# Last layer: key and value steps moved within the slots, tanh in pairs, token shift folded into the weights, centring by product

### What is the reference?

```python
def attention_layer(x, norm_w, Wq, Wkv, Wo, q_gamma, k_gamma):     # b 4, n 512, 16 heads of 64
    x = rmsnorm(x) * norm_w
    q, (k, v) = x @ Wq, split(x @ Wkv)
    q, k = (t / max(norm(t), 1e-12) * (g + 1) * 8 for t, g in ((q, q_gamma), (k, k_gamma)))   # per head
    sim = tanh(q @ k.T / 50) * 50 / 8                              # every query sees every key
    return (softmax(sim) @ v) @ Wo

def last_feed_forward(x, W_r, W_k, W_v, mu_r, mu_k):
    x_prev = x shifted by one token (a zero in front)
    r = sigmoid((mu_r * x + (1 - mu_r) * x_prev) @ W_r.T)
    k = (mu_k * x + (1 - mu_k) * x_prev) @ W_k.T
    return r * (square(relu(k)) @ W_v.T)

x = layernorm(x + mixer(x))                    # a linear scan over the tokens
x = layernorm(x + six_layers(x))               # each: windowed attention with rotary, then a gated feed-forward
x = layernorm(x + attention_layer(x, ...))
x = layernorm(x + last_feed_forward(x, ...))   # (4, 512, 128)
```

### What does the change do?

Four things are done. In slots 24 to 28 the key products, norms and their companions on ScalarE and VectorE stand at other places in each engine's order; a few steps of all slots change places too (the deviation behind the square of chunk 2, the order of GpSimd's head steps). In the attention ScalarE takes two units' tanh and then their two exponentials, where it took tanh of one unit and the exponential of the unit before. The last pair's totals are inverted by a logarithm and an exponential on ScalarE, not by a reciprocal on VectorE. In the last stage the centring is a product with the centring matrix (identity less 1/128), squared out of PSUM by ScalarE; the mix with the token before is folded into weights scaled ahead (`last_w`), so each mixed step is two accumulating products; and the gated result is centred by accumulating two products.

```diff
+        last_w = key_squares[:, :, :].rearrange("p g (k n) -> p (g k) n", n=P)
...
+                            claim("s0", S["total_logged"], 1)
                         pe.wait_ge(S["e_done"], PARTS - TILES + quarter + 1)
                         for z in range(2):
                             last = nc.tensor.matmul(bank["s0"][E * z:E * z + E, 0:QUERIES], ones[:, :], weights1[:, quarter, z, :],
...
+                    def center(h):
+                        part = half_columns(0, h)
+                        pe.wait_ge(S["c_mixed"], h + 1)
+                        f = claim(("f1", "o")[h], S["c_normed"], h + 1)
+                        nc.tensor.matmul(f[:, 0:part.stop - part.start], center_w[:, :], L["c_mix"][:, part], start=True, stop=True).then_inc(S["ln_mean"], 1)
+                    def variance(k, h):
+                        n, part = 2 * TILES + 2 * k + h + 1, half_columns(k, h)
+                        pe.wait_ge(S["ln_sq"], n)
+                        f = claim((("g0", "g2"), ("f1", "o"))[k][h], S["ln_logged"], n)
+                        nc.tensor.matmul(f[:, 0:part.stop - part.start], mean_w[:, :], L["c_sq"][:, part], start=True, stop=True).then_inc(S["ln_var"], 1)
+                    def mixed_step(name, which, h, read):
+                        part = half_columns(1, h)
+                        pe.wait_ge(S["c_normed"], h + 1)
+                        if h == 0:
+                            pe.wait_ge(S["shift_done"], 6)
                         f = claim(name, *read)
+                        nc.tensor.matmul(f[:, 0:P], last_w[:, 2 * which, :], L["c_x"][:, part.start + 1:part.stop + 1], start=True, stop=False)
+                        nc.tensor.matmul(f[:, 0:P], last_w[:, 2 * which + 1, :], L["c_x"][:, part], start=False, stop=True).then_inc(S["f_mm"], 1)
+                    def value_step(h):
+                        part = half_columns(1, h)
+                        pe.wait_ge(S["kk_done"], 1 + 2 * h + 1)
+                        f = claim(("f1", "o")[h], S["y_done"], 1 + h)
+                        nc.tensor.matmul(f[:, 0:P], last_w[:, 4, :], L["kk"][:, part], start=True, stop=True).then_inc(S["f_mm"], 1)
+                    def center_now(h):
+                        part = half_columns(1, h)
+                        f = claim(("g0", "g2")[h], S["c_normed"], 3 + h)
+                        nc.tensor.matmul(f[:, 0:P], center_w[:, :], L["c_x"][:, part.start + 1:part.stop + 1], start=True, stop=False)
+                    def center_gated(h):
+                        pe.wait_ge(S["y_done"], 1 + h)
+                        nc.tensor.matmul(bank[("g0", "g2")[h]][:, 0:P], center_w[:, :], L["y2"][:, half_columns(1, h)], start=False, stop=True).then_inc(S["ln_mean"], 1)
+                    center(0)
+                    center(1)
+                    variance(0, 0)
+                    variance(0, 1)
                     for h in range(2):
+                        mixed_step(("g1", "s0")[h], 1, h, (S["kk_done"], 1 + 2 * h))
+                        mixed_step(("f0", "s1")[h], 0, h, (S["gate1_done"], 1 + h))
+                    center_now(0)
+                    value_step(0)
+                    center_now(1)
+                    value_step(1)
+                    center_gated(0)
+                    center_gated(1)
+                    variance(1, 0)
+                    variance(1, 1)
...
@@ -631,6 +657,7 @@
                     at(variance, p - 3)
                     at(project, p, 3)
                     at(weigh, p - 2, 0)
+                    in_last(key_products, p - 5, 0)
                     at(weigh, p - 2, 1)
                     at(gates, p - 3)
                     at(turn, p - 1, 0)
@@ -638,16 +665,15 @@
                     in_last(key_center, p - 4)
                     at(project, p, 0)
                     at(project, p, 1)
+                    in_last(key_products, p - 5, 1)
                     at(values_of, p - 3)
                     in_last(key_variance, p - 4)
-                    in_last(key_products, p - 5, 0)
                     in_last(value_products, p - 5, 0)
-                    in_last(key_products, p - 5, 1)
+                    in_last(key_norms2, p - 5, 0)
                     in_last(value_products, p - 5, 1)
-                    in_last(key_norms2, p - 5, 0)
-                    in_last(key_norms2, p - 5, 1)
                     at(score, p - 1, 0)
                     at(score, p - 1, 1)
+                    in_last(key_norms2, p - 5, 1)
                     at(turn_output, p - 2, 0)
                     at(turn_output, p - 2, 1)
                     at(project, p, 4)
...
-                    for u in range(PARTS + 1):
-                        if u < PARTS:
-                            clamp(u)
-                        if u:
-                            exponents1(u - 1)
+                    for u in range(0, PARTS, 2):
+                        clamp(u)
+                        clamp(u + 1)
+                        exponents1(u)
+                        exponents1(u + 1)
 
...
@@ -852,6 +883,14 @@
                         inverse_root(part, bank[(("g0", "g2"), ("f1", "o"))[k][h]][:, 0:part.shape[-1]], EPS_LN, (S["ln_logged"], n), S["ln_rstd"])
                     table(LOG_EXP)
+                    r = L[f"r_total{(PAIRS - 1) % 2}"]
+                    act.wait_ge(S["tot_done"], PAIRS)
+                    act.wait_ge(S["o1_kept"], PAIRS - 2)
+                    nc.scalar.activation(r, bank["s0"][:, 0:QUERIES], ACT.Ln).then_inc(S["total_logged"], 1)
+                    act.wait_ge(S["total_logged"], 1)
+                    nc.scalar.activation(r, r, ACT.Exp, scale=-1.0).then_inc(S["total_logged"], 1)
+                    square(0, 0)
+                    square(0, 1)
                     deviation(0, 0)
                     deviation(0, 1)
                     table(TANH_EXP)
@@ -861,6 +900,8 @@
                         part = L["r_gate"][:, half_columns(1, h)]
                         nc.scalar.activation(part, bank[("f0", "s1")[h]][:, 0:part.shape[-1]], ACT.Tanh, scale=0.5).then_inc(S["gate1_done"], 1)
                     table(LOG_EXP)
+                    square(1, 0)
+                    square(1, 1)
                     deviation(1, 0)
                     deviation(1, 1)
...
@@ -885,12 +926,12 @@
                     at(square_centered, p - 3)
                     at(keep_probs, p - 2, 1)
                     at(inverse_norms, p - 1, 0)
+                    at(square_chunk, p, 2)
                     at(deviation, p - 3)
-                    at(square_chunk, p, 2)
                     split_next(p, 2)
-                    split_next(p - 1, 5)
                     at(square_chunk, p, 3)
                     at(gelu, p - 3)
+                    split_next(p - 1, 5)
                     at(keep_turned, p - 1, 0)
                     at(square_chunk, p, 0)
                     split_next(p, 0)
@@ -898,15 +939,15 @@
                     at(keep_turned, p - 1, 1)
                     in_last(square_centered_keys, p - 4)
                     at(square_chunk, p, 1)
+                    in_last(square_keys, p - 5, 0)
                     at(table_for_roots, p - 3)
                     in_last(key_roots, p - 4)
-                    in_last(square_keys, p - 5, 0)
                     in_last(square_keys, p - 5, 1)
                     in_last(keep_values1, p - 5, 0)
                     in_last(invert_key_norms, p - 5, 0)
+                    at(inverse_norms, p, 1)
                     in_last(keep_values1, p - 5, 1)
                     in_last(invert_key_norms, p - 5, 1)
-                    at(inverse_norms, p, 1)
                     split_next(p, 1)
                     at(keep_output, p - 2, 0)
                     split_next(p, 3)
...
                     dve.wait_ge(S["ln_sq"], TILES + t + 1)
+                    if t:
+                        dve.wait_ge(S["a_normed"], t)
+                        dve.wait_ge(S["a_scaled"], t)
...
@@ -1144,77 +1188,65 @@
                     for h in range(2):
                         blend(1, h, normal, L["y_sel"], L["c_past"], (S["a_normed"], TILES))
 
+                def scale_last_weights():
+
+                    dve.wait_ge(S["gamma_done"], 3)
+                    dve.wait_ge(S["n_norm2"], 2 * TILES)
+                    dve.wait_ge(D["last"], 16 * TAIL_PIECES)
+                    src = lambda k: tail[:, DEPTH % 2, PAIRS * C + k * C:PAIRS * C + (k + 1) * C]
+                    for k in range(2):
+                        nc.vector.tensor_scalar(last_w[:, 2 * k, :], src(k), col(COL_L1 + 1 + k), None, ALU.mult).then_inc(S["shift_done"], 1)
+                        nc.vector.tensor_scalar(last_w[:, 2 * k + 1, :], src(k), rest[:, k:k + 1], None, ALU.mult).then_inc(S["shift_done"], 1)
+                    nc.vector.tensor_scalar(last_w[:, 4, :], src(2), 0.5, None, ALU.mult).then_inc(S["shift_done"], 1)
+
                 def attention1():
                     for pair in range(PAIRS):
```

(83 more changed lines are left out.)

### What did one profiled run look like?

How to read it: one execution, slowest core, us unless ns; L and a number is a source line. 1 busy time by engine, 2 the same in 40 slices (tenths; PEclk the granted TensorE clock), 3 DMA queues, 4 the chain that set the end, 5 groups by cost and what they waited for, 6 DMA issues and landing times.

```text
span 553.0 us, 19027 instructions; the slowest of 8 cores (548.0 to 553.0 us)
## 1 busy us (share of the span) xinstructions
PE 492.5 (89%) x7468; PEld 404.8 (73%) x7468; DVE 425.5 (77%) x734; ACT 422.5 (76%) x904; POOL 310.1 (56%) x292
## 2 busy tenths in 40 slices
PE   4468899999999999899899999989997979878885
PEld 1346787988899888799788988878986857534444
DVE  3589899999999999999999989988996433323345
ACT  2345798888998898788888879978885664897864
POOL 5477588566876668756777648956550000045520
PEclk9999999999999999999999999999999997999996
DMA  7945511444334434333345432344321000000000
GB/s 164 233 123 132 129 39 49 127 135 105 82 100 121 112 101 120 111 98 104 80 119 145 112 85 73 102 140 136 91 70 51 2 2 0 1 1 1 1 0 11
DMA packets 28279, 47.08 MB, mean 85 GB/s; under 512 B 5152, under 2 KB 7072, under 8 KB 28192
## 3 DMA queue, kind: packets, MB, share of 16 engines
q1 hardware_dynamic: 28192, 45.87, 31.3%
HBM read 20.29 MB, written 0.13 MB: 37 GB/s over the span
## 4 chain that ended last, share of the span: by engine, by line
PE 74%; DVE 9%; issue 7%; ACT 6%; DMA 2%; SPq 1%; DVEq 0%; ACTq 0%
PE ps_s L396 7%; PE ps_f L414 7%; PE ps_f L437 6%; PE ps_s L374 5%; PE ps_gg L404 4%; PE ps_gg L346 4%; PE ps_gg L347 4%; PE ps_gg L348 4%; PE ps_o L354 3%; PE ps_gg L354 3%; PE ps_gg L384 3%; PE ps_f L450 3%; DVE products L994 3%; PE ps_o L346 2%; DMA raw<-in_wqkv 2%
## 5 line engine op out<-in xcount | busy, mean ns | idle before, releaser
L1309 POOL TENSOR_TENSOR qk<-qk,rnorm 128x512 f32<-128x512 f32 x96 | 98.3, 1043 | 102.7 <-ACT rnorm L715 102.7
L1303 POOL TENSOR_TENSOR qk<-products 128x512 f32<-128x512 f32 x96 | 122.0, 1281 | 10.3 <-DVE products L994 10.3
L994 DVE TENSOR_TENSOR products<-ps_gg,table 128x1024 f32<-128x1024 f32 x72 | 85.5, 1215 | 0.0
L1322 POOL TENSOR_TENSOR v_block<-v_block 128x514 f32<-128x514 f32 x21 | 24.3, 1155 | 91.3 <-ACT v_block L839 91.1
L664 ACT ACT_TABLE_LOAD x53 | 68.0, 1283 | 1.7 <-PEq L1418 0.7
L1000 DVE TENSOR_REDUCE norm<-square 128x8 f32<-128x512 f32 x96 | 65.0, 678 | 0.7
L1283 POOL TENSOR_TENSOR w_split<-raw,w_split 128x512 fp32r<-128x512 f32 x36 | 46.0, 1288 | 13.5 <-ACT w_split L688 13.5
L706 ACT ACTIVATE square<-ps_gg 128x512 f32<-128x512 f32 x72 | 42.9, 597 | 7.8 <-PE ps_gg L348 7.5
L396 PE MATMUL ps_s<-v_block,pT 128*32 128x128 f32 x1536 | 46.9, 274 | 0.0
L346 PE MATMUL ps_gg<-w_split,xs_high 128*128 128x512 f32 x96 | 43.2, 449 | 4.1 <-DVE products L994 2.8
L414 PE MATMUL ps_f<-oT,tail 128*128 128x128 f32 x384 | 46.8, 275 | 0.0
(11 more groups left out here) (217 smaller groups left out, 1229.2 us busy)
## 6 DMA issues: line engine op xcount, KB each, us to landing
v_block<-v SPq DMA_DIRECT2D x144, 128.0 KB, 2.4
raw<-in_wqkv SPq DMA_DIRECT2D x42, 256.0 KB, 4.2
tail<-in_tail SPq DMA_DIRECT2D x24, 272.0 KB, 4.5
v_block<-v SPq DMA_DIRECT2D x84, 64.0 KB, 2.0
v_block<-v_block SPq DMA_DIRECT2D x2, 512.0 KB, 10.5
qks<-in_qks SPq DMA_DIRECT2D x6, 128.0 KB, 4.0
tail<-in_last SPq DMA_DIRECT2D x4, 176.0 KB, 2.7
rope<-in_rope SPq DMA_DIRECT2D x1, 512.0 KB, 7.7
```

Of the source, the lines that this page charges most:

```text
L994: nc.vector.tensor_tensor(products[:, c, :, :].rearrange("p k (h e) -> p k h e", e=E), heads(bank_of[c]).unsqueeze(1).to_broadcast([P, 2, ...
L1303: nc.gpsimd.tensor_tensor(split(qk[:, c, :]), split(products[:, c, 0, :]), split(products[:, c, 1, :])[:, :, ::-1, :], ALU.add).then_inc(a ...
L1309: nc.gpsimd.tensor_tensor(part, part, rnorm[:, s % 2, c, :].unsqueeze(2).to_broadcast([P, 8, E]), ALU.mult).then_inc(scaled[c], 1)
```

### What were the times without the change?

| | us |
|---|---|
| time, median of 3 (lowest to highest) | 556.65 (555.79 to 558.14) |
| the profiled execution: its own time | 554.82 |
| the profiled execution: span of the slowest core (of all: 548.0 to 553.0) | 553.0 |
| TensorE busy in that span | 492.5 (89%) |
| VectorE busy | 425.5 (77%) |
| ScalarE busy | 422.5 (76%) |
| GpSimd busy | 310.1 (56%) |

### What was expected?

Attention was taken as bound by a loop between ScalarE and TensorE, other slots by TensorE's pace. Gains of 8 (attention), 3.5 (last slots) and 0.8 us (totals) sum to 12.3 us, giving 544.3 us, range 538.5 to 549.5.

### Did it help?

Change in run time: -3.0%.

| | before | changed |
|---|---|---|
| time, median (lowest to highest), us | 556.46 (555.79 to 558.14) | 540.47 (536.85 to 541.93) |
| span of the slowest core in the profiled execution, us | 553.0 | 538.2 |

The ratio is 0.9698, with a 95% interval of 0.9646 to 0.9751: 16.0 us less. The forecast was 544.3 us.

The account below looks back on a forecast made before the run.

Parts of the forecast that it names:

- the attention: Attention over all keys: tanh in pairs makes scores a block ahead; at most 11.8 us gained, taken as 8 us.
- the last stage: Last stage: loses shift and subtractions on VectorE, adds six products at a clock of 0.51; counted as even.
- the last slots: Slots 27 and 28, TensorE idle: key products fill about 0.8 us in each of four slots, near 3.5 us.
- the last pair's totals: Last pair's reciprocal of 1.77 us becomes a logarithm and an exponential, near 0.9 us; 0.8 us gained.
- the clock's share in the last slots: Last slots: some of the cold clock (0.68) goes as key products fill holes; included in the near 3.5 us.
- the moves in all slots: Steps moved in all slots: counted as nothing, since TensorE sets their pace.
- a loop through two in-order queues: Attention: tanh waits for scores queued behind a weighing that waits for ScalarE's last exponential; 6.56 us per head pair.
- without a gap: Attention: with tanh in pairs ScalarE runs continuously, needing 5.08 us per pair instead of 6.56 us.
- eight key products in 1.71 and 0.89 us: Slots 27 and 28: the same eight key products take 1.71 us there and 0.89 us later.
- The strongest rival of the forecast: 24 slots: reordering makes TensorE wait 0.6 us more each, 14 us in all; chance of over 0.5% slower 0.02.

Follow-up runs that it names:

- Spare products: Kernel before plus products whose result nobody reads, placed where TensorE waits in the last slots and last stage, nothing moved or removed; 0.9964 of before (0.9927 to 1.0002).

### Why was the prediction right, and which terms were off?

The prediction was 544.3 us with a range of 538.5 to 549.5, by a sum of 8 us in the attention, 3.5 us in the last slots, 0.8 us in the last pair's totals and nothing elsewhere. The kernel took 540.47 us, 16.0 us less than before. The direction and the main cause were right. Three terms were mis-sized: the clock's share in the last slots, the last stage, and the moves in all slots. The first two gave 5.7 us more than forecast and the third took 3.5 us back; that the errors offset each other in part, and the total came out only 3.8 us off, is luck.

**The main cause of the 16 us is the order of tanh and exponentials on ScalarE, 8.6 us in the attention.** It was forecast that the attention is held by a loop through two in-order queues: a tanh waits for a score product, which stands on TensorE behind a weighing, which waits for ScalarE's last exponential. With nothing changed but that order, the attention went from 49.7 to 41.1 us, just as in the whole change, and ScalarE's wait for score products fell from 6.9 us to 0.4 us on one core of each. The chain of the kernel before shows the loop: weighing, scores, tanh, exponential, weighing, two turns and 6.57 us for a pair. The forecast took 8 us; the stretch measured 8.6, and the whole kernel with this order alone 6.7 (5.2 to 8.3). One detail was wrong: ScalarE was to run without a gap at 5.08 us a pair. It does so only in the first pairs (5.0 us). From the third on a pair takes 5.24 us, because TensorE has become the bound: in 27 us it is busy for 27.00, ScalarE for 26.44.

**The last slots were taken at 3.5 us and gave 6.5.** Key products were to fill the time in which TensorE waits for VectorE's sums, 0.8 us in each of four slots, 3.2 us, with 0.3 us for the clock. The moved steps put alone into the kernel before took that stretch from 48.6 to 42.1 us. The filled time came out as forecast: TensorE's idle time there fell from 6.2 to 3.0 us. It did so in part by luck, as the holes are not those that were named. On the slowest core the wait for the feed-forward's sum and the mixture fell from 1.4 to 0.5 us, in one slot and not in four; the waits for the centred mixture (2.1 us) are gone, and that for the scaled input of the feed-forward fell from 1.2 to 0.3 us. The term that failed is the clock, put at 0.3 us. With as many instructions TensorE was busy for 42.6 us before, at a clock of 0.90, and for 39.1 us at 1.00: 3.5 us. Not all of that need lie on the path, so a second reading was taken: on cores with the same clock, 0.96, the stretch took 46.9 us before and 42.9 us with the steps moved, which leaves 2.5 us of the 6.5 to the clock. So the clock was worth 2.5 to 3.5 us, and it rose because the holes were filled. Spare products in the kernel before do not settle it, as they only raised the clock from 0.90 to 0.93 there, and gained 0.6 us. The prediction also speaks of eight key products in 1.71 and 0.89 us; they are four products in eight instructions, 0.43 and 0.22 us each. The Trainium skill ("TensorE: Matmul & The Clock Gate", "What's actually happening") has two levels, 1.2 and 2.4 GHz, and says that activity releases the lower one; the trace agrees, with four key products at 1.71 us in the low stretch and 0.89 us outside it, and a granted clock of 1.00 once the holes are filled.

**The last stage was counted as even and gave 2.65 us.** The prediction set six added products at a low clock of 0.51 against the steps removed from VectorE, and took neither from a chain; the clock of the new stage was 1.00. The new last stage alone gave 2.7 us, and 0.9 us more in the totals, where 0.8 had been forecast for a logarithm and an exponential in place of the reciprocal (they took 0.38 and 0.42 us, not 1.77). Between the first sum and the first relu the path went from 5.32 to 3.64 us: gone from it are the two scalings and two blends of the shift, and the subtraction and squaring by VectorE turned into one square by ScalarE. The eight products of the folded mix stand back to back, the first two of them ahead of the relu, but at a clock of 1.00 they take 0.22 us each, where one took 0.43 us at the low level before. The clock is at least 1.2 us of the gain: spare products that raised it from 0.59 to 1.00 in the kernel before took the stage from 11.45 to 10.2 us. The fewer steps are then at most 1.5 us; which of the two is larger is not shown.

**The moves in all slots were counted as nothing and cost about 3.5 us**, since TensorE was said to set their pace. Alone they made the kernel slower, 1.0064 of before (1.0041 to 1.0087), and the 24 slots went from 373.5 to 377.4 us (kernels with the old order there lie between 373.5 and 375.5). TensorE's pace there hangs on VectorE's rotary products. ScalarE splits the last chunk of the next layer's weights later, so GpSimd's sine addition moves onto VectorE's guard of the norms (the maximum that keeps a norm above zero), which then takes 1.27 us and not 0.17; the products behind the guard are late and TensorE waits 0.76 us. One period grew by about 1 us in the first and fifth layer; in the second it did so too, but kernels with the old order vary there by as much. The collision was there before: 96 of 384 guards took over 0.3 us, each ending within 0.04 us of a GpSimd instruction. Such waits came to 4.3 us a core in the 24 slots before and 7.2 us with all the moves. With the split of chunk 5 put back and all the other moves kept they came to 3.1 us, the 24 slots took 373.5 us again and the kernel 0.9959 of before. The Trainium skill ("SBUF — State Buffer", "🔬 SBUF: two separate sides") calls the port pair that VectorE and GpSimd share an exclusive lock, held for a whole instruction; the trace agrees, as the guard ended with the GpSimd instruction it had started behind. The strongest rival of the forecast, a loss of 0.6 us in each of 24 slots, was this mechanism at a quarter of its size (3.5 of 14 us).

The four parts measured alone multiply to 0.977, and the whole measured 0.970. The five intervals are wide enough for that difference, and by stretches the parts add up: -8.6, -6.5, +3.9, -2.7 and, in the totals, -1.4 make -15.3 us, against 15.8 by stretches in the whole.

### What carries over to other kernels?

When two engines feed each other and neither is full, look for a loop through their queues before making anything faster: here four lines of order were worth 8.6 us in the attention, up to the point at which the next engine was full. When holes of TensorE are filled, count the instructions around them too: they ran at a higher clock, which was worth about as much as the holes. Do a change's parts one at a time even when the whole wins, because a loss hides in a gain: 3.5 us here. When a serial stage is costed, walk both chains step by step; work taken off an engine and work added to another do not cancel unless both are on the chain.

### What did the runs show of the hardware?

A VectorE instruction of 16 columns (SBUF to SBUF, 0.17 us alone) took 1.27 us when it started 0.05 us behind a GpSimd instruction of 1.28 us. The tensor-tensor products with one input from PSUM and one from SBUF kept their length: in the kernel before, 348 of them ran beside GpSimd's work and 215 away from it, with a median of 1.21 us both times. So a tiny instruction can be what a busy GpSimd delays.
